# The message steps of a two-layer graph network: GpSimd's loop written out, a semaphore for each gather and each mask, own-state products of the first tile first

**Profiler page.** The page is one execution under the profiler, slowest core; times in us unless marked ns, Lnnn a source line. Parts: engine busy times, 40 slices in busy tenths (PEclk is TensorE's granted clock), DMA queues, the critical chain, the costliest instruction groups (busy, mean ns, idle before and its releaser), DMA issues. The chain is left out here.

```text
span 2606.5 us, 36548 instructions
## 1 busy us (share of the span) xinstructions
PE 2207.7 (85%) x7534; PEld 1259.5 (48%) x7534; DVE 1799.5 (69%) x3162; ACT 1379.3 (53%) x2429; POOL 1666.1 (64%) x1678
## 2 busy tenths in 40 slices
PE   6998999999999999999555556569987996888876
PEld 3554455555555555555233333346654664455544
DVE  5665666667667667666377777769986996666664
ACT  5776777877877877877232222235442443222222
POOL 3345666766766766764477777467747774677765
PEclk9999999999999999999766666589998998988888
DMA  3446554454454454453234444312211222111121
GB/s 118 133 134 113 118 142 130 122 143 130 120 145 130 118 146 130 118 146 115 80 109 112 111 115 113 89 40 59 56 47 42 61 57 53 32 47 48 47 53 39
DMA packets 263787, 251.74 MB, mean 97 GB/s; under 512 B 67112, under 2 KB 203329, under 8 KB 263738
## 3 DMA queue, kind: packets, MB, share of 16 engines
q1 hardware_dynamic: 203490, 206.22, 28.1%
q0 software_dynamic: 59200, 44.60, 8.0%
q10 hardware_dynamic: 1048, 0.40, 0.1%
HBM read 84.79 MB, written 166.80 MB: 97 GB/s over the span
## 5 line engine op out<-in xcount | busy, mean ns | idle before, releaser
L733 POOL TENSOR_TENSOR arena<-arena 128x500 f32<-128x500 f32 x300 | 373.8, 1248 | 378.4 <-ACT arena L1242 351.8
L827 POOL DMA_INDIRECT work<-h_rows,row_stage x300 | 400.5, 1335 | 139.8 <-POOL row_stage L824 69.9
L969 DVE SCALAR_TENSOR_TENSOR bank<-bank,bias_h,arena 128x500 f32<-128x500 f32 x300 | 223.3, 744 | 204.7 <-PE bank L1449 199.1
L780 POOL DMA_INDIRECT arena<-h_rows,row_stage x200 | 255.2, 1276 | 94.8 <-issue 48.8
L1449 PE MATMUL bank<-arena,Whh 128*128 128x500 f32 x600 | 301.9, 585 | 6.1 <-DVE arena L984 6.1
L1442 PE MATMUL bank<-arena,Whh 128*128 128x500 f32 x600 | 304.0, 588 | 1.4 <-DVE edge_cols L920 0.9
L1447 PE MATMUL bank<-arena,Whh 128*128 128x500 f32 x600 | 301.3, 584 | 0.0
L1553 PE MATMUL bank<-work,Wet 128*128 128x500 f32 x600 | 273.5, 600 | 24.4 <-DVE work L1115 24.4
L1237 ACT ACTIVATE arena<-bank,bias_g 128x500 f32<-128x500 f32 x300 | 203.3, 678 | 113.1 <-PE bank L1442 112.9
L1418 PEld LDWEIGHTS bank<-ident,arena 128*125 128x125 f32 x1200 | 177.8, 188 | 144.2 <-issue 134.1
L1242 ACT ACTIVATE arena<-bank,bias_g 128x500 f32<-128x500 f32 x300 | 203.1, 677 | 65.1 <-PE bank L1447 39.9
(11 more groups left out here) (187 smaller groups left out, 4512.6 us busy)
## 6 DMA issues: line engine op xcount, KB each, us to landing
h_rows<-arena SPq DMA_DIRECT2D x100, 448.0 KB
h_rows<-arena SPq DMA_DIRECT2D x200, 224.0 KB
arena<-in_x SPq DMA_DIRECT2D x100, 224.0 KB
out<-arena SPq DMA_DIRECT2D x100, 224.0 KB
h_rows<-work SPq DMA_DIRECT2D x75, 224.0 KB
work<-slot_type SPq DMA_DIRECT2D x25, 250.0 KB, 4.2
work<-slot_dst SPq DMA_DIRECT2D x24, 250.5 KB, 3.5
h_rows<-zero_rows SPq DMA_DIRECT2D x25, 224.0 KB
```

Of the source, the lines that this page charges most:

```text
L733: p.tensor_tensor(Keep[:, l % 2, :], Zg[:, l % 2, :], Fd[:, par * LANES + l, :] if s == 0 else Hd[:, l, :], ALU.mult).then_inc(d_keep, 1)
L780: p.indirect_dma_start(rows[:, b, j * wide:(j + 1) * wide], None, table, bass.IndirectOffsetOnAxis(ap=row_stage[:, b, w, j:j + 1], axis=0) ...
L827: p.indirect_dma_start(HG[:, b, j * D:(j + 1) * D], None, h_rows[t], bass.IndirectOffsetOnAxis(ap=row_stage[:, b, 0, j:j + 1], axis=0),).t ...
L969: v.scalar_tensor_tensor(out=n_banks[q % 3], in0=n_banks[q % 3], scalar=bias_h[:, 2:3], in1=Rg[:, b, :], op0=ALU.add, op1=ALU.mult).then_i ...
```

**Timings so far.**

| what | before |
|---|---|
| median of 3 runs | 2609.35 us (2608.68 to 2612.54) |
| profiled execution's own time | 2608.27 us |
| span of the profile | 2606.5 us |
| PE busy | 2207.7 us (85%) |
| VectorE busy | 1799.5 us (69%) |
| ScalarE busy | 1379.3 us (53%) |
| GpSimd busy | 1666.1 us (64%) |
| first gather of the message steps issued at | 1698.3 us |
| gathers, 300 | mean 1335 ns |
| row writes of the last step, 100 | mean 1224 ns |

**Task.**

```python
h = features
for _ in range(STEPS):                                  # STEPS = 3
    t = jnp.einsum('nd,kod->kno', h, W_et) + b_et[:, None, :]   # K = 4 types
    msg = t[etypes, src]
    a = jax.ops.segment_sum(msg, dst, num_segments=n_nodes)
    h = _gru_cell(a, h, W_ih, b_ih, W_hh, b_hh)
gate = jax.nn.sigmoid(jnp.concatenate([h, features], axis=1) @ i_w.T + i_b)
return gate * (h @ j_w.T + j_b)
# gru: r, z = sigmoid(a@Wi + h@Wh) ; n = tanh(a@Wi_n + r*(h@Wh_n)) ; h' = (1-z)*n + z*h
```

**Modification.** The semaphores for staging the indices go; each of the four gathers of a tile gets its own semaphore, and each of the four masks counts on its own. GpSimd's loop over the tiles is written out, so the indirect DMAs read their indices in place and the copies to a staging tile go. GpSimd makes the low part of tile 0 ahead of the gathers and that of tile i+1 in its step i (before: tile i in step i). TensorE does the own products of tile 0 first. ScalarE copies the rows of the last tile ahead of its state.

```diff
@@ -818,37 +816,25 @@
 
                 def fetch(i, b):
 
-                    if not (isinstance(i, int) and i < 2):
+                    if i >= 2:
                         pool.wait_ge(b_turned, i + (c - 1))
-                    ks = slice(i * J, (i + 1) * J) if isinstance(i, int) else bass.ds(i * J, J)
-                    p.tensor_copy(row_stage[:, b, 0, :], (h_idx if t else h0_idx)[:, ks]).then_inc(b_staged, 1)
-                    alone(pool, b_staged, i + (c + 1), pool_passed)
                     for j in range(J):
+                        k = i * J + j
                         p.indirect_dma_start(HG[:, b, j * D:(j + 1) * D], None, h_rows[t],
-                                             bass.IndirectOffsetOnAxis(ap=row_stage[:, b, 0, j:j + 1], axis=0),
-                                             ).then_inc(b_rows_in[b], 16)
+                                             bass.IndirectOffsetOnAxis(ap=(h_idx if t else h0_idx)[:, k:k + 1], axis=0),
+                                             ).then_inc(b_rows_in[b][j], 16)
 
                 def put_rows(i, b):
 
-                    ks = slice(i * J, (i + 1) * J) if isinstance(i, int) else bass.ds(i * J, J)
-
-                    need(pool, b_o_put[b], i * 32 if b == 0 else (i - 1) * 32)
-                    p.tensor_copy(row_stage[:, b, 1, :], put_idx[:, ks]).then_inc(b_o_staged, 1)
-                    alone(pool, b_o_staged, i + 1, pool_passed)
-                    alone(pool, b_o, i + 1, pool_passed)
+                    pool.wait_ge(b_o, i + 1)
                     for j in range(J):
-                        p.indirect_dma_start(out, bass.IndirectOffsetOnAxis(ap=row_stage[:, b, 1, j:j + 1], axis=0),
+                        k = i * J + j
+                        p.indirect_dma_start(out, bass.IndirectOffsetOnAxis(ap=put_idx[:, k:k + 1], axis=0),
                                              OB[:, b, j * D:(j + 1) * D], None, bounds_check=N - 1,
                                              oob_is_err=False).then_inc(b_o_put[b], 16)
 
-                def step(i, b, last):
-                    if not (isinstance(i, int) and i + 2 >= ET):
-                        fetch(i + 2, b)
-                    if t < STEPS - 1:
-                        step_own_low(pool, p, t, i)
-                    elif not (isinstance(i, int) and i < 2):
-                        put_rows(i - 2, b)
-
+                if t < STEPS - 1:
+                    step_own_low(pool, p, t, 0)
                 if t:
 
                     pool.wait_ge(b_turned, c)
@@ -856,7 +842,13 @@
                         pool.wait_ge(b_h_stored[b], MOVED * n * t)
                 fetch(0, 0)
                 fetch(1, 1)
-                run(pool, step, ET, 3)
+                for i in range(ET):
+                    if i + 2 < ET:
+                        fetch(i + 2, i % 2)
+                    if t < STEPS - 1 and i + 1 < ET:
+                        step_own_low(pool, p, t, i + 1)
+                    elif t == STEPS - 1 and i >= 2:
+                        put_rows(i - 2, i % 2)
             put_rows(ET - 2, (ET - 2) % 2)
             put_rows(ET - 1, (ET - 1) % 2)
             for b, n in ((0, (ET + 1) // 2), (1, ET // 2)):
@@ -1112,9 +1104,9 @@
                         dve.wait_ge(b_relu, i + 1)
                     need(dve, b_msg, i + c)
                     for k in range(K):
-                        ins = v.scalar_tensor_tensor(out=MK[:, k, :], in0=types[:, all_of(i)], scalar=float(k),
-                                                     in1=banks[0][:, 0:T] if t else RG[:], op0=ALU.is_equal, op1=ALU.mult)
-                    ins.then_inc(b_masked, 1)
+                        v.scalar_tensor_tensor(out=MK[:, k, :], in0=types[:, all_of(i)], scalar=float(k),
+                                               in1=banks[0][:, 0:T] if t else RG[:], op0=ALU.is_equal,
+                                               op1=ALU.mult).then_inc(b_masked, 1)
                     v.tensor_scalar(hot[:, b, :], types[0:12, all_of(i)], part_type[:, 0:1], None,
                                     ALU.is_equal).then_inc(b_hot, 1)
 
@@ -1320,7 +1312,7 @@
 
                 def relu_of(i):
                     act.wait_ge(b_turned, i + 1)
-                    need(act, b_masked, i)
+                    need(act, b_masked, i * K)
                     a.activation(RG[:], banks[0][:, 0:T], ACT.Relu).then_inc(b_relu, 1)
 
                 def own_highs(i):
@@ -1338,14 +1330,25 @@
                     need(act, b_n_mm, i + c)
                     a.activation(sum_high, AG[:, b, :], ACT.Copy).then_inc(b_sum_high, 1)
 
+                def keep_state(i):
+
+                    alone(act, b_h, i + (c + 1), act_passed)
+                    a.activation(H[:, all_of(i)], HN[:], ACT.Copy).then_inc(b_h_kept, 1)
+
+                def copy_rows(i, b):
+
+                    act.wait_ge(b_h_turned, i + (c + 1))
+                    need(act, b_h_stored[b], uses(i, b, MOVED) + MOVED * t * ((ET + 1 - b) // 2))
+                    a.activation(HR[:, b, :], banks[6][0:P, :], ACT.Copy).then_inc(b_h_copied, 1)
+
                 def finish(i, b):
 
-                    if t < STEPS - 1:
-                        alone(act, b_h, i + (c + 1), act_passed)
-                        a.activation(H[:, all_of(i)], HN[:], ACT.Copy).then_inc(b_h_kept, 1)
-                        act.wait_ge(b_h_turned, i + (c + 1))
-                        need(act, b_h_stored[b], uses(i, b, MOVED) + MOVED * t * ((ET + 1 - b) // 2))
-                        a.activation(HR[:, b, :], banks[6][0:P, :], ACT.Copy).then_inc(b_h_copied, 1)
+                    if t < STEPS - 1 and isinstance(i, int) and i == ET - 1:
+                        copy_rows(i, b)
+                        keep_state(i)
+                    elif t < STEPS - 1:
+                        keep_state(i)
+                        copy_rows(i, b)
                     else:
                         act.wait_ge(b_gate_mm, i + 1)
                         need(act, b_q, i)
@@ -1542,14 +1545,16 @@
                 state = H if t else F
 
                 def fetched(i, b):
-                    pe.wait_ge(b_rows_in[b], uses(i, b, 16 * J) + 16 * J * (1 + t * ((ET + 1 - b) // 2)))
-                    need(pe, b_masked, i + c)
-                    turn(banks[0], HG[:, b, :]).then_inc(b_turned, 1)
+                    need(pe, b_masked, i * K + c * K)
+                    for j in range(J):
+                        pe.wait_ge(b_rows_in[b][j], uses(i, b, 16) + 16 * (1 + t * ((ET + 1 - b) // 2)))
+                        ins = m.transpose(banks[0][:, j * P:(j + 1) * P], HG[:, b, j * D:(j + 1) * D], ident[0:P, 0:P])
+                    ins.then_inc(b_turned, 1)
 
                 def messages(i, b):
-                    pe.wait_ge(b_masked, i + (c + 1))
                     need(pe, b_sum, i + c)
                     for k in range(K):
+                        pe.wait_ge(b_masked, i * K + (c * K + k + 1))
                         m.matmul(banks[1][:, 0:T], Wet[:, k, :], MK[:, k, :], start=(k == 0), stop=False)
                     pe.wait_ge(b_hot, i + (c + 1))
                     m.matmul(banks[1][:, 0:T], Bet[:], hot[:, b, :], start=False, stop=True).then_inc(b_msg, 1)
@@ -1577,12 +1582,7 @@
                     else:
                         readout(i)
 
-                def step(i, b, last):
-                    first = isinstance(i, int) and i == 0
-                    if not last:
-                        messages(i + 1, 1 - b)
-                    if not (isinstance(i, int) and i + 2 >= ET):
-                        fetched(i + 2, b)
+                def own(i):
 
                     pe.wait_ge(b_own_high, i + (c + 1))
                     for k, used in enumerate((b_r, b_z, b_m1)):
@@ -1594,7 +1594,15 @@
                             pe.wait_ge(b_own_low, i + (c + 1))
                         ins = m.matmul(bank_ap, Whh_part[:, 0, k, :], own_low, start=False, stop=(k == 2))
                     ins.then_inc(b_own_mm, 1)
+
+                def step(i, b, last):
+                    first = isinstance(i, int) and i == 0
+                    if not last:
+                        messages(i + 1, 1 - b)
+                    if not (isinstance(i, int) and i + 2 >= ET):
+                        fetched(i + 2, b)
                     if not first:
+                        own(i)
                         finish(i - 1)
 
                     pe.wait_ge(b_sum_high, i + (c + 1))
@@ -1613,6 +1621,7 @@
                     if t == STEPS - 1 and not first:
                         readout_rows(i - 1)
 
+                own(0)
                 fetched(0, 0)
                 messages(0, 0)
                 fetched(1, 1)
```

More of the change, by code:

```diff
@@ L359, in gnn_kernel @@
         b_idx_steps = sem("b_idx_steps")
-        b_staged = sem("b_staged")
-        b_rows_in = [sem(f"b_rows_in{b}") for b in range(2)]
+        b_rows_in = [[sem(f"b_rows_in{b}{j}") for j in range(J)] for b in range(2)]
         b_turned = sem("b_turned")
@@ L394, in gnn_kernel @@
```

(1 more changed line is left out.)

**After the run.** New time over old: 1.0723, so slower.

| | before | after |
|---|---|---|
| median | 2610.94 us (4 runs, 2608.68 to 2613.1) | 2798.93 us (4 runs, 2797.54 to 2803.2) |
| ratio | | 1.0723 (95% interval 1.0704 to 1.0741) |
| first gather of step 0 to that of step 1 | 257.4 us | 362.8 us |
| step 1 to step 2 | 247.8 us | 354.1 us |
| first gather of step 2 to the end of the span | 403.0 us | 380.5 us |

The changed kernel is 7.2% slower. By the traces steps 0 and 1 lose 105.4 and 106.4 us and step 2 gains 22.5 us. (The first gathers start at 1698.33, 1955.75 and 2203.53 us of the span before, and at 1701.02, 2063.80 and 2417.94 us after; the spans are 2606.5 and 2798.4 us.)

The account below looks back on a forecast made before the run. TensorE was taken to bound steps 0 and 1, GpSimd's indirect DMAs to set step 2's pace. From 2609 us, plus 185 for the closed loop, minus 43 of gains, came 2751 us, 8 in 10 between 2705 and 2810.

Parts of the forecast that it names:

- main step: Steps 0 and 1: GpSimd's low part ahead of the gathers closes a loop over one tile, costing about 185 us.
- slower gathers and more of the low clock: Upper case: gathers slow down under load and TensorE's clock is low more often, giving 2810 us.
- The length of the loop: Steps 0 and 1: one round of waits takes 12.6 us a tile, 13.1 us with a partly lowered clock.
- Landing: Part of the loop: from the last gather's start to the transposes, 3.5 us.
- The number of tiles: Steps 0 and 1: 13.1 us against 8.7 us over 21 tiles in two steps costs about 185 us.
- Step 2: Two index copies go and transposes follow each gather: about 1 us a tile gained, 25 us.
- The heads of the steps: Head of each step: copies, singly released masks and own products moved into idle time gain about 6 us, 18 us in all.
- the sum of the gains: Step 2's tiles and the heads of all steps together gain 43 us.
- The other side: GpSimd gets its low part early, the loop never closes, only gains stay: 2566 us; chance of faster by over 0.2%: 0.06.

**Why the prediction was right in its direction and its main step, and where its sizes were off.**

The forecast was 2751 us, between 2705 and 2810; the kernel took 2798.93 us, near the upper end, where I had put slower gathers and more of the low clock.

**The loop.** The main step was that GpSimd's low part of tile i+1 (the remainder of the tile's own state), now ahead of the gathers of tile i+3, closes a loop over one tile: own products, high part, low part, four gathers, landing, transposes, next own products. This is the cause of the measured slowdown: with only that order put back the changed kernel took 2566.48 us in place of 2798.93, and the shift alone in the kernel before brought it from 2613.05 to 2935.01 us. Before, the same gathers served a tile that TensorE reached one step later, so the loop had two tiles' time and TensorE set the pace, with 9.1 us a tile in step 0 and 8.8 us in step 1. Neither the written-out loop nor the semaphore for each gather and mask slows anything.

**The length of the loop: right in three terms, too short in one.** From the own products' end to the low part's end I had 2.1 us, and in one tile of the changed kernel's step 0 it is 2.15 (1867.98 to 1870.13). For the way to the start of the fourth gather I had 4.83 us; it is 5.04 us, since one gather takes 1.52 us while the others take 1.21. Landing: 3.5 against 3.36. But for the last transpose and the nine own products I had 2.2 us, and it is 3.27 us in that tile (1878.53 to 1881.80) and 3.6 us as the mean of 22 tiles of step 0 (3.1 to 4.2). I had allowed 0.5 us for a lower clock as an average over the tile. The low clock falls on the loop itself, behind TensorE's waits for the gathers: from 1878.60 to 1879.60 us the granted clock is 1.00, from 1879.90 to 1881.60 it is 0.50, and from 1879.93 the matmuls last 0.62 us in place of 0.39. They start 0.42 us apart in place of 0.23, the step from 2.4 GHz to 1.2. At 1883.24 us they are back at 0.39 us, during the sum products, which are not in the loop. So the mean tile takes 14.2 us and not 13.1. With two gathers moved ahead TensorE waits less, its clock stays at 1.00, and the tile takes 10.2 us. The Trainium skill ("TensorE: Matmul & The Clock Gate", HAM oscillation: how this bites in real kernels) describes a kernel whose batches of matmuls each wait for a DMA and so each begin at the low clock. The trace agrees for 8 of the 22 tiles, where the own products begin at the low clock; in the other 14 they begin at the high clock and fall after two to five of the nine.

**The number of tiles.** I counted 21 tiles a step at 8.7 us before; the trace of step 0 has 22 intervals, of 14.22 us against 8.83 us with the order put back. For both steps 22 x 2 x (14.22 - 8.83) is 237 us, and the measured cost of the order is 232 us (2798.93 less 2566.48); I had 185 us. This term, mis-sized by 47 us, is nearly the whole miss of 48 us.

**Step 2.** I expected about 1 us a tile, 25 us, because two index copies go and the transposes follow each gather, while the loop of write, gather, transpose and readout spans two tiles; 6 us more were to come at the head of the step. By the traces step 2 gains 22.5 us in all. The first row write of one tile follows that of the tile before it by 15.38 us in the kernel before (mean of 20 intervals, 2249.85 to 2557.46) and by 14.55 us in the changed one (2458.59 to 2749.52), so the loop brings about 17 us and not 25. From the first gather to the first write it is 46.3 us before and 40.7 after, which is the head. The step took 388.5 us in place of 403.0 when only GpSimd's loop was written out and its copies dropped, so 14.5 us of the gain are GpSimd's alone. The loop still binds there and not GpSimd's busy time, as GpSimd's timeline of the changed kernel in step 2 shows:

```profile
2621.14 1.19 POOL L832 DMA_INDIRECT out<-work,put_idx  x1 [0.30 <-issue]
2622.63 1.23 POOL L823 DMA_INDIRECT work<-h_rows,h_idx  x1 [0.30 <-issue]
...
2627.30 1.21 POOL L823 DMA_INDIRECT work<-h_rows,h_idx  x1 [0.30 <-issue]
2633.38 1.22 POOL L832 DMA_INDIRECT out<-work,put_idx  x1 [4.87 <-DVE work L1134]
```

The gather of 2622.63 follows the write with 0.30 us and no copy between them, but the next write waits 4.87 us for VectorE's finished rows.

**The heads of the steps, and the sum of the gains.** I expected 6 us at the head of each step, 18 us in all, from earlier masks, missing copies and moved own products. No run has them alone. All gains together were to be 43 us, and without the new order the change gains 46.6 us (2613.05 less 2566.48). That the sum is so near is in part luck, since its parts miss in opposite directions: by the trace of that run steps 0, 1 and 2 gain 11.5, 7.1 and 24.3 us, where I had 6, 6 and 31. I had taken TensorE to bound steps 0 and 1 at 8.7 us a tile, but in step 0 before the low parts follow one another every 9.06 us (1730.48 to 1929.86, 22 intervals), so there the tiles gained too.

**The other side.** The strongest way to a faster kernel was that the loop never closes and only the gains stay, 2566 us. With the old order the kernel takes 2566.48 us. With the new order the loop closes, and that it would is what the forecast rested on.

**What to carry to other kernels.**

When an operation moves ahead of another in an engine's list, write down what the moved one waits for, and follow that round through the other engines: if the way comes back to the same list, the period is its length divided by the tiles that it spans. Here one place in the order made two tiles one and 8.8 us 14.2, although GpSimd was busy for less than half of the time. And a stretch of matmuls that lies behind waits of TensorE is to be priced by itself, not at the average clock of the stage: here it took 3.6 us where 2.2 us had been counted.

**What the runs showed of the hardware that was not expected.**

In step 0 VectorE's masks and GpSimd's low part took longer where they ran at the same time. The four masks of a tile in step 0 take 2.45 us in the changed kernel, where GpSimd's low part comes after them, and 3.51 us in the changed kernel with the old order of low part and gathers, where they run beside it; first the changed kernel's timeline, then that one's:

```profile
1865.95 2.45 DVE L1107 SCALAR_TENSOR_TENSOR work<-edge_bytes,work 128x500 f32<-128x500 f32 x4 [3.52 <-ACT work L1316]
```

```profile
1858.26 3.51 DVE L1110 SCALAR_TENSOR_TENSOR work<-edge_bytes,work 128x500 f32<-128x500 f32 x4
```

The low part itself takes 1.76 us there (1858.29) and 1.26 us in the changed kernel. In step 1 of the same run, where the masks read PSUM and not SBUF, they take 2.40 us (2054.81) and the low part 1.26 us (2056.91), but the two overlap there by only 0.3 us, so no run tells what the masks' source has to do with it. This is beside the main cause, since it is the faster of the two kernels that has it.

The clock also fell with short waits. In 22 tiles of step 0 of the changed kernel TensorE waits for gathers 60 times ahead of its transposes, 67.0 us in all and 1.7 us at the longest, and the granted clock is 0.86 over them. With two gathers moved ahead it waits 22 times, 27.2 us in all and 1.6 us at the longest, and the clock is 1.00.
